# A soft-rope attention layer and two local attention layers: the two stages joined into one program per engine

### What is the reference?

```python
# x: (8, 512, 128); all float32
def attn(x, Wq, Wk, Wv, Wr, Wo):                    # 16 heads of 8, 4 nodes per head
    q, k, v = heads(x @ Wq), heads(x @ Wk), heads(x @ Wv)
    node_probs = softmax((x @ Wr).reshape(B, S, 16, 4).transpose(0, 2, 1, 3))
    expected_pos = cumsum(node_probs, axis=2) - node_probs
    cos, sin = tables interpolated at expected_pos
    cos_w = einsum('bhsk,bhskd->bhsd', node_probs, cos)      # sin_w likewise
    q_r = q * cos_w + rotate_half(q) * sin_w                 # k_r likewise
    scores = q_r @ k_r.T * 8 ** -0.5 + log(node_probs @ node_probs.T + 1e-8)
    return (softmax(causal(scores)) @ v) @ Wo

def layer(x, ...):                                  # 8 heads of 64, window 64
    q, k, v = split(shift_token(x) @ wqkv)
    q, k = rotary_xpos(l2norm(q) * qs, l2norm(k) * ksc)
    x = x + local_attention(q, k, v) @ wo           # each block of 64 sees itself and the one before
    h = layernorm(shift_token(x)) * lg + lb
    a, g = split(h @ w1 + b1)
    return x + (a * gelu(g)) @ w2 + b2

x = layernorm(x + attn(x, ...))
y = layer(layer(x, ...), ...)                       # DEPTH = 2
return layernorm(x + y)
```

### Which lines change?

Both stages become generators, one per engine and stage, that yield at fixed places. One block runs for each engine first the soft-rope generator, and between its steps 64 to 69 that of the local stage for slots 0 to 5 (FIRST_MAXIMA = 6); slot 6 and all later ones follow the last rope step. The barriers and the set-up block go. Local weights of the front are loaded by SyncE at step 57, the inputs of units 0 and 1 at step 62, and VectorE scales the tables at step 64; the other weights are issued by SyncE in unit 1's place of its order, behind the last rope store, and the gate biases are folded at slot 10. The buffers of the two stages share room in an order that lets early slots have buffers that the rope stage is done with, and the PSUM banks of the local stage are numbered anew. In the front of batch 0 VectorE does the sums and the remainders of the splits that GpSimd did; in that of batch 1 it does the "parts" and the weighted cosines; the input of batch 2 is loaded at step -6 instead of -4.

```diff
-THIRD = {"turn x": (0, 0), "values 0": (0, 1), ...
+THIRD = {"load x": (-6, 0), "turn x": (0, 0), "values 0": (0, 1), ...
+WEIGHTED_SECOND = {(-1, 2): (3,), (0, 0): (0,), (0, 1): (1,), (0, 2): (2,)}
...
 # soft rope, VectorE, behind the rope products of a part
+                    if b == 0 and n % 2:
+                        dve.wait_ge(S["turned"], n + 1)
+                        both = turned[n // 2]
+                        dve.tensor_tensor(both[:, 0, :], both[:, 0, :], both[:, 1, :], ALU.add).then_inc(S["qk_sb"], 1)
+            for t in TWO:
+                if batch_at(("high q", "high k")[t], r, part) == 0:
+                    dve.wait_ge(S["high_sb"], t + 1)
+                    dve.tensor_tensor(turned[t][:, 1, :], turned[t][:, 0, :], s3[:, 0, t, :], ALU.subtract).then_inc(S["rem_sb"], 1)
+                if batch_at(("mid q", "mid k")[t], r, part) == 0:
+                    dve.wait_ge(S["mid_sb"], t + 1)
+                    dve.tensor_tensor(s3[:, 2, t, :], turned[t][:, 1, :], s3[:, 1, t, :], ALU.subtract).then_inc(S["split_sb"], 1)
...
 # soft rope, VectorE, at the end of front(r, part)
+            if batch_at("parts", r, part) == 1:
+                dve.wait_ge(S["pn_sb"], 2)
+                dve.wait_ge(S["U_sb"], FREQS)
+                for n, (dst, one, two, op) in enumerate(((pos, pos, pn, ALU.subtract), (pos, pT, pos, ALU.mult), (phere, pT, pos, ALU.subtract))):
+                    dve.tensor_tensor(dst[:], one[:], two[:], op).then_inc(S["parts_sb"], 1)
+                    dve.wait_ge(S["parts_sb"], 4 + n)
+            for f in WEIGHTED_SECOND.get((r, part), ()):
+                at = FREQS + (f + 1) % FREQS + 1
+                dve.wait_ge(S["cs_ps"], 1)
+                dve.wait_ge(S["G_sb"], at)
+                dve.tensor_tensor(V[:, f, :], G[:, f, :], pos[:], ALU.mult).then_inc(S["V_sb"], 1)
+                dve.wait_ge(S["V_sb"], at)
+                dve.tensor_tensor(G[:, f, :], G[:, f, :], phere[:], ALU.mult).then_inc(S["U_sb"], 1)
...
 # soft rope, GpSimd: the same operations
-                        if b is not None:
+                if b is not None and b >= 1:
...
-                    if b is not None:
+            if b is not None and b != 1:
...
-        nc.all_engine_barrier()
...
 # local stage: the set-up block goes
-        with nc.Block() as block:
-            @block.sync
-            def _(sp):
-                for l in range(DEPTH):
-                    load_front_weights(sp, l)
-                    sp.dma_start(w1[l][:], io["L0_ffn_w1"][l]).then_inc(S["consts_sp"], 16)
-                sp.wait_ge(S["consts_sp"], 16 * LOADS_SP)
-            @block.scalar
-            def _(act):
-                load_constants(act)
-                for l in range(DEPTH):
-                    load_tail_weights(act, l)
-                act.wait_ge(S["consts_act"], 16 * LOADS_ACT)
...
-        nc.all_engine_barrier()
...
-        S0, X0, Q, K, V, T = 0, 2, 4, 5, 6, 7
+    Q, K, V, T, X0, S0 = 0, 1, 2, 3, 4, 6
...
 # local stage, SyncE
+        sp.wait_ge(rope["split_kept"], 16 * 6 * BATCH)
+        sp.wait_ge(rope["pT_kept"], 16 * BATCH)
+        for l in range(DEPTH):
+            load_front_weights(l)
+        for dst, name in ((mask_k, "mask_k"), (mask_q, "mask_q"), (neg_sel, "neg_sel")):
+            sp.dma_start(dst[:], io[name]).then_inc(S["early_in"], 16)
+        yield
+        for b in TWO:
+            sp.wait_ge(rope[f"stored{b}"], 16)
+            load_h(b)
+        yield
                 for k in range(UNITS + 4):
...
-                    if k + 1 < UNITS:
+            if 1 <= k < UNITS - 1:
                         load_h(k + 1)
...
                     if 1 <= k < UNITS + 1:
                         move_values(k - 1)
+            if k == 1:
+                for l in range(DEPTH):
+                    load_tail_weights(l)
...
 # local stage, TensorE
+        pe.wait_ge(rope["max_sb"], 4 * PAIR_COUNT)
+        pe.wait_ge(S["early_in"], EARLY)
+        pe.wait_ge(S["zeroed"], ZEROED)
                 for g in range(SLOTS):
+            if g == FIRST_MAXIMA:
+                pe.wait_ge(rope["E_sb"], 3 * PAIR_COUNT)
+                pe.wait_ge(rope["Ot_sb"], PAIR_COUNT)
+                pe.wait_ge(rope["lnv_sb"], BATCH)
+                pe.wait_ge(S["cleared"], CLEARED)
...
-                        project_tile(n, g)
+                yield from project_tile(n, g)
+            if g == FOLD_SLOT:
+                pe.wait_ge(S["late_in"], LATE)
+                fold_gates()
...
+            if g < FIRST_MAXIMA:
+                yield
...
 # local stage, VectorE
+        dve.wait_ge(S["early_in"], EARLY)
+        dve.wait_ge(rope["sT_ps"], 3 * PAIRS * (BATCH - 1))
+        dve.wait_ge(rope["v2_sb"], HEADS_A * (BATCH - 1))
+        for buf in (mS[:], KT[0][:, :, 0:WINDOW], hT[0][64:P, 0:1], hT[1][64:P, 0:1]):
+            dve.memset(buf, 0.0).then_inc(S["zeroed"], 1)
+        for buf in v[0:2]:
+            dve.memset(buf[:, :, :, HD_B:HD_B + 1], 1.0).then_inc(S["zeroed"], 1)
+        for l in range(DEPTH):
+            for i in range(TILES):
+                for a in TWO:
+                    dve.tensor_tensor(tab[l][:, a, i, :, :], tab[l][:, a, i, :, :], scales[l][:], ALU.mult).then_inc(S["tabled"], 1)
+        dve.wait_ge(S["zeroed"], ZEROED)
+        dve.wait_ge(S["tabled"], DEPTH * TILES * 2)
+        yield
...
+            if g == FIRST_MAXIMA:
+                dve.wait_ge(rope["x1_sb"], BATCH)
+                for buf in (v_even[0][64:P, 0, :, :], v_even[1][64:P, 0, :, :], KT[1][:, :, 0:WINDOW]):
+                    dve.memset(buf, 0.0).then_inc(S["cleared"], 1)
+                dve.memset(v[2][:, :, :, HD_B:HD_B + 1], 1.0).then_inc(S["cleared"], 1)
...
+def one_after_other(first, second, meet):
+
+    for place in ((r, part) for r in range(FIRST_STEP, LAST_STEP + 1) for part in range(3)):
+        next(first)
+        for _ in range(meet.get(place, 0)):
+            next(second)
+    for stage in (first, second):
+        for _ in stage:
+            pass
...
+WEIGHTS_AT, FIRST_INPUTS_AT, TABLES_AT = (57, 2), (62, 2), (64, 0)
+EARLY_SLOTS_AT = range(PAIR_COUNT, PAIR_COUNT + FIRST_MAXIMA)
...
+                one_after_other(rope_on["sync"](sp), local_on["sync"](sp), {WEIGHTS_AT: 1, FIRST_INPUTS_AT: 1})
+                one_after_other(rope_on["tensor"](pe), local_on["tensor"](pe), {(r, part): 1 for r in EARLY_SLOTS_AT for part in range(3)})
+                one_after_other(rope_on["vector"](dve), local_on["vector"](dve), {TABLES_AT: 1, **{(r, 2): 1 for r in EARLY_SLOTS_AT}})
+                one_after_other(rope_on["scalar"](act), local_on["scalar"](act), {(r, 2): 1 for r in EARLY_SLOTS_AT})
+                one_after_other(rope_on["gpsimd"](pool), local_on["gpsimd"](pool), {(r, 2): 1 for r in EARLY_SLOTS_AT})
```

More of the change, by code:

```diff
@@ new lines, in soft_rope_stage @@
+        w_qk = sb("w_qk", [P, 4, DIM])
+        v1, probe = ring(V1_RING - 1, "v1", [P, TILES, HEADS_A, AUG]), ring(V1_RING - 1, "probe", [P, TILES, HN])
+        x1T = ring(2, "x1T", [P, SEQ])
+        v1.append(sb("v1_last", [P, TILES, HEADS_A, AUG]))
+        probe.append(sb("probe_last", [P, TILES, HN]))
+        q6.append(sb("q6_1", [P, PAIRS, SEQ], BF16))
+        k6.append(sb("k6_1", [P, PAIRS, SEQ], BF16))
+        xT = ring(XT_RING, "xT", [P, SEQ])
+        E = ring(2, "E", [P, 2, sum(E_COLS)])
@@ L215, in soft_rope_attention @@
[L215 to L250, removed]
@@ new lines, in soft_rope_stage, with batch_at, scores_at @@
+    FIRST, FRONT, LATE = 16 * 2, 16 * 4, 16 * (5 + PAIRS)
+    def batch_at(step, r, part):
+        first, where = WHEN[step]
+        for b, places_of in ((0, ZEROTH), (1, SECOND), (2, THIRD)):
+            if places_of.get(step) == (r, part):
+                return b
+        b, off = divmod(r - first, PAIRS)
+        if off or where != part or not 0 <= b < BATCH or b < 3 and step in (ZEROTH, SECOND, THIRD)[b]:
+            return None
+        return b
+    def scores_at(r, part):
+        late = {(2, 1): (), (2, 2): ((r - S_LAG, 1),), (3, 0): ((r - S_LAG - 1, 2),), (3, 1): ((r - S_LAG, 0), (r - S_LAG, 1))}
+        return [(g, c) for g, c in late.get((r % PAIRS, part), ((r - S_LAG, part),)) if 0 <= g < PAIR_COUNT]
@@ new lines, in places, with pair_at, group_turned, front_bank @@
+    def places():
+        return ((r, part) for r in range(FIRST_STEP, LAST_STEP + 1) for part in range(3))
+    def pair_at(r):
+        return r if 0 <= r < PAIR_COUNT else None
+    def group_turned(r, part):
+        return r // GROUP_A - 1 if part == 1 and r % GROUP_A == 0 and GROUP_A <= r <= PAIR_COUNT else None
+    def front_bank(b):
+        return S0 if b == 1 else F
+    def rope_bank(b, n):
+        return (F, M0, M0 + 1, M0 + 2, M0 + 3, S0 + 1)[n] if b == 0 else F
+    def passed(eng, sem, n, most):
+        if n > 0:
+            eng.wait_ge(S[sem], min(n, most))
@@ new lines, in sync, with keep_split, load_constants @@
+    def sync(sp):
+        for dst, src in ((w_vr[:], io["w_vr"]), (ident[:], io["ident"])):
```

(183 more changed lines are left out.)

2240 lines of the change are left out of this document (1048 added, 1192 removed).

### What did one profiled run look like?

The page is one execution under the profiler, slowest core; times in us unless marked ns, Lnnn a source line. Parts: engine busy times, 40 slices in busy tenths (PEclk is TensorE's granted clock), DMA queues, the critical chain, the costliest instruction groups (busy, mean ns, idle before and its releaser), DMA issues. The chain is left out here.

```text
span 1347.7 us, 37751 instructions
## 1 busy us (share of the span) xinstructions
PE 1174.9 (87%) x15917; PEld 625.8 (46%) x15917; DVE 914.1 (68%) x1464; ACT 679.4 (50%) x1068; POOL 599.7 (44%) x667
## 2 busy tenths in 40 slices
PE   5267999999999888347799999999999999999985
PEld 3023333333333333123565666656665666656652
DVE  8889797878866663137666776667666776777532
ACT  3325756657564555213354555455644655555442
POOL 5755436373561310316555445544455445544300
PEclk8687999999999999858899999999999999999997
DMA  1522426243451411221112101210122022110200
GB/s 53 121 83 50 105 52 134 51 106 83 78 117 43 113 33 22 88 77 36 46 45 53 40 23 45 53 53 18 38 60 58 14 60 53 53 38 25 53 26 16
DMA packets 61779, 77.97 MB, mean 58 GB/s; under 512 B 9474, under 2 KB 47532, under 8 KB 60588
## 3 DMA queue, kind: packets, MB, share of 16 engines
q1 hardware_dynamic: 56272, 74.28, 22.7%
q10 hardware_dynamic: 5340, 1.28, 0.4%
HBM read 40.44 MB, written 19.92 MB: 45 GB/s over the span
## 5 line engine op out<-in xcount | busy, mean ns | idle before, releaser
L1611 POOL TENSOR_TENSOR b_W<-b_W,b_rot 128x512 f32<-128x512 f32 x128 | 160.5, 1274 | 278.2 <-DVE b_rot L1518 278.2
L589 DVE TENSOR_REDUCE a_mN<-a_ps 128x2 f32<-128x256 f32 (+3 forms) x256 | 202.7, 818 | 56.6 <-PE a_ps L385 56.1
L709 ACT ACTIVATE a_E<-a_ps 128x768 f32<-128x768 f32 (+1 forms) x192 | 168.8, 879 | 134.7 <-PE a_ps L411 132.0
L425 PE MATMUL a_ps<-a_E,a_v 128*36 128x512 f32 (+3 forms) x1024 | 176.9, 445 | 17.2 <-DVE a_Ot L609 9.8
L1219 PE MATMUL b_ps<-b_w_qkv,b_hT 128*128 128x512 f32 x384 | 186.5, 621 | 6.0 <-DMA b_hT<-xs 4.4
L1517 DVE TENSOR_TENSOR b_W<-b_ps,b_tab 128x512 f32<-128x512 f32 x128 | 87.9, 687 | 114.5 <-ACT b_sq L1383 114.5
L1375 ACT ACTIVATE b_E<-b_ps 128x512 f32<-128x512 f32 x128 | 69.4, 595 | 156.5 <-PE b_ps L1187 156.4
L1570 POOL TENSOR_TENSOR b_W<-b_W,b_rn 128x512 f32<-128x512 f32 x128 | 130.1, 1044 | 1.9
L1219 PEld LDWEIGHTS b_ps<-b_w_qkv,b_hT 128*128 128x128 f32 x384 | 69.0, 194 | 79.6 <-issue 64.2
L379 PE MATMUL a_ps<-a_k,a_q 48*64 48x128 bf16 (+3 forms) x1024 | 78.6, 308 | 29.0 <-DMA a_k<-split_rows 19.5
L425 PEld LDWEIGHTS a_ps<-a_E,a_v 128*36 128x36 f32 x1024 | 46.1, 112 | 108.4 <-issue 63.7
(11 more groups left out here) (190 smaller groups left out, 2612.0 us busy)
## 6 DMA issues: line engine op xcount, KB each, us to landing
a_Pq<-kept_probs SPq DMA_DIRECT2D x128, 72.0 KB
b_v_even<-b_v SPq DMA_DIRECT2D x16, 520.0 KB, 5.2
b_v_even<-b_v SPq DMA_DIRECT2D x16, 390.0 KB, 6.2
split_rows<-a_s SPq DMA_DIRECT2D x16, 384.0 KB, 2.6
a_q<-split_rows SPq DMA_DIRECT2D x32, 192.0 KB, 4.1
a_k<-split_rows SPq DMA_DIRECT2D x32, 192.0 KB, 5.3
split_rows<-a_s SPq DMA_DIRECT2D x16, 256.0 KB, 2.1
b_xT<-xs SPq DMA_DIRECT2D x16, 256.0 KB, 2.8
```

The lines of the kernel that those rows point to most:

```text
L425: last = pe.matmul(ps[64 * e:64 * e + NODES * AUG, PV, P * j:SEQ], v2[:, j, at:at + NODES * AUG], E[g % 2][:, e, E_OFF[j]:E_OFF[j] + E_COL ...
L589: dve.tensor_reduce(mN[G_ % 2][:, i, 2 * pp:2 * pp + 2], ps[:, first:first + 2, off:off + P * i + P], AX_X, ALU.max).then_inc(S["max_sb"], 1)
L709: act.activation(E[g % 2][:, :, CHUNK_OFF[c]:CHUNK_OFF[c] + n], ps[:, S0:S0 + 2, 0:n], ACT.Exp, scale=SCALE_A).then_inc(S["E_sb"], 1)
L1611: pool.tensor_tensor(w, w, r, ALU.add).then_inc(S["add_sb"], 1)
```

### What were the times without the change?

| | before |
|---|---|
| time, median of 3 | 1351.32 us |
| the profiled execution's own time | 1349.46 us |
| its span in the profile | 1347.7 us |
| TensorE (PE) busy | 1174.9 us (87%) |
| VectorE (DVE) busy | 914.1 us (68%) |
| ScalarE (ACT) busy | 679.4 us (50%) |
| GpSimd (POOL) busy | 599.7 us (44%) |
| mean granted TensorE clock | 0.952 |

### What did the forecast say?

The prediction took the kernel, where the change acts, to be bound by a hand-over, not by an engine's work. Join 55 us and start 5 us saved: 1351.3 - 55 - 5 = 1291 us, between 1277 and 1312 us.

### Faster or slower?

The edit saved 2.9% of the run time.

The changed kernel takes 1310.04 us (median of 4 runs, 1308.82 to 1313.71) against 1350.67 us for the kernel before in the same comparison: a ratio of 0.9712, 95% interval 0.9695 to 0.973, or 40.6 us less. The prediction was 1291 us, 60 us less, between 1277 and 1312 us.

The account below looks back on a forecast made before the run.

Parts of the forecast that it names:

- The forecast of faster, from the hand-over: Between the soft-rope stage's last matmul and slot 6's projections lie some 72.7 us, bound by a hand-over; faster had chance 0.96.
- 6 us of the slots hide in the score steps and 15 us lengthen them: Slots 0 to 5, about 21 us of work, fall into rope steps 64 to 69; 6 us hide, 15 us lengthen them.
- The way to the other side that the prediction named: Engines wait at inserted pieces and late loads stall slots 8 to 12; 65 us more gives 1356 us; slower had 0.02.
- The 3 us for the end of the last rope step: From its last matmul on, the last rope step's end, some 3 us, still stands ahead of slot 6.
- Nothing charged behind the join: Late weights, issued by SyncE behind the last rope store, should land just ahead of slot 10; nothing was charged for them.
- Sum of the join: Joining the soft-rope and local stages saves about 72.7 - 15 - 3 = 55 us.
- The start, 5 us: At the kernel's start, VectorE's splits about 3 us sooner and the third batch's input loaded earlier save 5 us.
- the eleven products that VectorE takes over: At the start, VectorE takes over eleven products of the second batch, counted against the gain without a size of its own.
- The steady part of the local stage should not move: In the local stage, the steady part was to stay unchanged.

### Why was the prediction right in direction and 19 us off in size?

**The forecast of faster, from the hand-over: right, and it is the main cause.** The measured 1310.04 us lie inside the forecast range, 2 us below its upper end. The prediction held that the kernel was bound at the join by a hand-over and not by work. Between the last matmul of the soft-rope stage and the first projection of the local stage TensorE had 38.5 us with 4.7 us of work; after the change the corresponding wait is 4.6 us. Two runs show how the wait went. With the barriers and the set-up block gone, but the local slots, the front weights, the inputs and the tables all behind the rope steps, the kernel took 1330.91 us: from the start of the last rope matmul to the first projection it was 18.9 us instead of 39.8 us. With the loads early and the slots still behind, it took 1309.75 us, and the distance was 1.0 us. Loading early is thus worth 21.2 us, about half of the 40.6 us that the change gained. The rest is the start of the kernel (4.5 us) and what else had stood one behind the other: the barriers, the weights of the tails, the folding and the input load. No run separates these from one another. The slots between the steps and slot 6's wait gave part of it back, as the next points say.

**The forecast that 6 us of the slots hide in the score steps and 15 us lengthen them: wrong, the term that failed.** The score steps grew by 29.6 us, twice the 15 us. Of the error, 5.3 us is the size of the inserted work: TensorE's busy time in the steps rose by 26.25 us, where 21 us were estimated. This was to be read from the kernel before, where TensorE was busy for 26.19 us in the same six slots: the estimate priced every slot's projections at 2.81 us, where the 36 matmuls took 20.3 us, and four cells of transposes at 4.4 us, where they took 5.9 us. The other 9.4 us are the 6 us that were to hide and 3.4 us by which TensorE's idle time rose instead, from 6.25 to 9.6 us.

The prediction put the inserted slots' own waits at nothing. One after the other the steps and the slots had 6.25 and 6.8 us of idle time, together 13.1 us, of which 9.6 us stayed; so the overlap saved 3.4 us, where the forecast had counted on 18 us (33.0 - 15). Where only projections were put in it worked: up to 540 TensorE was idle for 2.16 us of 26. From 540 to 572, when the slots had reached the chain of a reduction on VectorE, small operations on GpSimd and a logarithm on ScalarE, it was idle for 7.44 us of 32.2, at a granted clock of 0.89: 4.3 us in front of the slots' transposes, and 2.4 us for the rope's exponentials. ScalarE waited 3.28 us at that logarithm for GpSimd, with those exponentials behind it.

Without any interleaving the kernel took 1309.75 us, ratio 0.971 against 0.9712 with it. The traces of the two leave it 2 to 3 us: from the last row maximum to slot 6 it is 74.5 us with the interleaving (512.11 to 586.64) and 77.5 us without (510.99 to 588.52). So the six slots cost nearly as much between the rope steps as behind them, where they took 35.9 us. The way to the other side that the prediction named, engines that wait for one another at the inserted pieces, came true in this part, though not at its price of 65 us; loads so late that slots 8 to 12 stall did not.

**The 3 us for the end of the last rope step: too small by 2.9 us.** From the start of the last rope matmul at 580.77 to slot 6's first matmul at 586.64 it is 5.9 us: behind the normalise VectorE clears four buffers, from 584.79 to 586.28. The wait has a second price. The granted clock fell to 0.72 between 580 and 590, and slot 6's six matmuls took 5.13 us instead of the 2.81 us of slot 5 in the kernel before.

**Nothing charged behind the join: about 3 us missed.** The late weights came in time, as forecast; there is no wait at the fold. But the six slots after the join took 59.3 us instead of 56.4 us: the fold's 2.45 us, formerly part of the hand-over, and slot 6 at the lower clock are in them.

**Sum of the join:** 55 us were forecast (72.7 - 15 - 3 = 54.7). Until slot 6 starts, 109.9 us became 72.6 us, a gain of 37.3 us, and 2.9 us were given back by slot 12: 34.4 us. The missing 20.3 us are 14.6 us in the score steps, 2.9 us in the wait and 2.9 us behind it. Over the whole kernel the start adds 0.5 us to what is missing, and 1.3 us came that were not forecast: in the last unit two matmuls took 2.07 us in the profile before and 1.13 us in the one after, at granted clocks of 0.61 and 1.00. No run says why, so as far as is known that part is luck.

**The start, 5 us: right in size, and it hangs on the moved work.** The last maximum of the soft-rope stage came at 512.11 instead of 516.64, so 4.5 us. VectorE does the first splits 3.0 us sooner. With those splits and the second batch's products back on GpSimd, and the third batch's input still loaded early, the kernel took 1316.42 us, ratio 0.9752, some 5.4 us more than the change. There the input's wait of 5.75 us only moved: TensorE waited 5.93 us for ScalarE's copy of the same batch. The prediction counted the eleven products that VectorE takes over as a price. No run moved them alone, but the traces speak against a price. Beside GpSimd, these operations of VectorE ran at less than half their speed: a scalar operation on 128x512 took 1.26 us with GpSimd active and 0.43 us without, a three-operand one 1.63 and 0.69 us. From 48 to 64 VectorE did 27 operations in 15.4 us; in the kernel before it did 11 in 15.7 us while GpSimd did another 11. The Trainium skill, page "SBUF — State Buffer", section "SBUF: two separate sides", says that GpSimd and VectorE share one pair of ports, and that an operation of GpSimd, or one of VectorE in a two-port mode or with two inputs in SBUF (these only against a GpSimd operation that reads SBUF), takes the pair as an exclusive lock for its whole length. The trace agrees: the slowed operations are those beside GpSimd's, while in the local stage VectorE's products with one input in PSUM took 0.69 us beside GpSimd (one from 599.92 on in the kernel before, beside a GpSimd product from 599.58 to 600.85).

**The steady part of the local stage should not move: right.** From slot 12 to slot 63 the distance between the traces stays between 38.7 and 39.0 us.

**Where interleaving does pay.** With the six slots three rope steps later, under the last steps of the soft-rope stage, the kernel took 1304.15 us, ratio 0.9674, 5.6 us less than with no interleaving; the changed kernel's own ratio is 0.9712. There the chain of node totals, centring and normalising had left TensorE waits of 0.7 to 1.2 us each, and a wait of 4.75 us at the end, which became 2.97 us. The intervals of the two (0.9646 to 0.9701 and 0.9688 to 0.9732) overlap a little; the traces agree in the direction: from the soft-rope stage's last row maximum to slot 6 it is 70.9 us, against 77.5 us with no interleaving and 74.5 us in the changed kernel.

### What carries over to other kernels?

When two stages are joined, price the parts apart: the loads and set-up that can start early, and the work that is to be overlapped. The first is read as a gap; here the 39.8 us of it fell to 5.9 us. The second is to be priced by the time that the inserted work had taken by itself, its own waits with it, and not by its matmuls alone: here 33.0 us of slots, put into steps that were 78% busy, lengthened them by 29.6 us. Inserted work paid more where the receiving stage was a chain of single steps. The traces also suggest, though no run tried it, to keep instructions that wait for a third engine away from a queue that feeds the bottleneck.

### What did the runs show of the hardware that was not expected?

At the start of this kernel some of VectorE's operations depended on GpSimd so strongly that work on GpSimd was a loss: 0.43 against 1.26 us and 0.69 against 1.63 us for the same instruction alone and beside it, while GpSimd's own products beside it took 1.3 to 1.7 us. Taking 17 operations from GpSimd to VectorE was worth about 5.4 us. After 4.6 us without a matmul the granted clock in the window of 10 us was 0.72, and the next six matmuls took 5.13 us instead of 2.81 us: part of them ran at the lower of the two levels, 1.2 instead of 2.4 GHz. With no interleaving the same six, after a wait of 2.97 us, took 4.51 us, and six that followed a matmul at once took 2.74 us. In the kernel before, the loads of the hand-over ran from two queues; ScalarE's was busy issuing from 562.42 to 584.56, and VectorE and TensorE went on at 586.3, so the issue of many small loads stood at the end of it. The front weights and inputs by themselves, issued from one queue behind the rope steps, were in after 13.4 us (554.76 to 568.16). The Trainium skill, page "Trainium Kernel Development and Optimization", section "Key Constraints", says that DMAs from several engines' queues share the same 16 DMA engines and that more queues save only issue time. No run here varied the number of queues by itself.
